# One core: the first image's MLP up-projection placed inside the last attention step of a vision tower

## Chip, cores and metric

The kernel runs on one core of one Trainium2 chip. The metric is the device time of one execution in microseconds (us), the median of several runs. Engines go by the profile's names: PE (matrix products), DVE (vector), ACT (scalar functions), POOL (second vector engine), SP (DMA issue).

## What is computed

A Haar wavelet tokenizer turns 8 images of 256 x 256 into 256 tokens of width 256 each; a class token is put ahead of every image. Then come one attention block with an MLP and one mixture-of-experts layer. The part that the change touches:

```python
q_f = jax.nn.elu(jnp.einsum('bhnd,hdf->bhnf', q, proj)) + 1.0
k_f = jax.nn.elu(jnp.einsum('bhnd,hdf->bhnf', k, proj)) + 1.0
kv = jnp.einsum('bhnf,bhnd->bhfd', k_f, v)
attn = jnp.einsum('bhnf,bhfd->bhnd', q_f, kv)
z = 1.0 / (jnp.einsum('bhnf,bhf->bhn', q_f, k_sum) + EPS_ATTN)
x = residual + (attn * z[..., None]) @ w_out.T + b_out      # heads merged
x = _layernorm(x, gamma, beta)
h = jax.nn.gelu(x @ w1.T + b1, approximate=False)           # up-projection, 256 -> 1024
x = x + h @ w2.T + b2                                       # down-projection
```

Attention is linear: 16 heads of width 16 with 64 features each, no score matrix. The class rows run through the same layers.

## The kernel before

All work is cut by image g (0 to 7); an image's 256 tokens are T = 2 tiles of 128 rows. Each engine runs a program of its own, written out by hand, and semaphores join them (a semaphore's name stands in the order pieces below as "waits ..."). So the order on an engine is the order in the code, and an instruction that waits holds back everything behind it on that engine.

On PE, `attention_step(g)` (L1996) is a row of pieces for three images: `key_features(g)`; two `qk(g+1)`, with the two `attend(g-1)` between them; `query_features(g)`; `key_values(g)` (32 matmuls that write 34 columns each); `att_T(g-1)` (4 transposes); `values(g+1)`; `out_rows(g-1)` (output projection). `attend` is 16 matmuls of 34 columns for each of the two tiles. Image 7 is the last, so its step has no qk and no values. `hidden` (L2115) is the up-projection in 4 units of 4 matmuls of 256 columns, `mlp_out` the down-projection in two halves, `x1_T` (L2045) the 4 transposes ahead of `hidden`. After step 7, L2161 to L2176 hold image 0's MLP and the rest of image 7's attention: x1_T(0), attend(7) twice, two units of hidden(0), att_T(7), the other two units, out_rows(7), class_attend, mlp_out(0), x1_T(1), mlp_out(0), class_T. Then `routing_step(1)` starts with hidden(1).

The features of an image are 8 banks. For each, PE writes a bank (key features banks 0 to 3, query features 4 to 7), DVE takes the negative part (L1129), ACT does Relu (L1561) and Exp (L1562) of `bank_out`, and POOL adds the two (L780, semaphore f_sum). attend(g) waits for all 8 sums of its image (f_sum 8g+8) and for `kvbd`, the assembled key-value blocks (DVE L1157).

`attended` (L520) gives the second attend of images 6 and 7 a PSUM bank of its own, so that it needn't wait until DVE has read the first (attention_rows, L1091). On ACT the Gelu of `hidden` (L1628) needs another function table than Exp, and a table load (ACT_TABLE_LOAD) stands where the function changes. DVE's x1_rows (L1083) adds the residual to out_rows' result, class_rows (L1175) finishes the class rows' attention, and the small reduce at L1327 sets sel_ready, for which PE waits ahead of routing_step(1).

## Time and profile before

| what | us |
|---|---|
| runs | 721.48, 722.02, 723.03; median 722.02 |
| the profiled execution: its own time | 721.75 |
| its span | 720.0 |
| PE busy in the span | 683.8 (95%) |
| DVE, ACT, POOL busy | 346.0, 296.0, 294.8 |

Span times start at the first profiled instruction; 1.75 us of the profiled execution lie outside the span. PE is busy almost throughout, so what matters is when PE waits and at which clock it runs. The column PEclk of the profile gives the granted clock of TensorE: 1.00 is 2.4 GHz, 0.50 is 1.2 GHz. A matmul's row in the timeline gives its start and duration; since matmuls overlap at their ends, a piece's price is best taken from its start to the start of the next.

### The profile page before, as it was taken

What the parts mean: (1) busy time and instruction counts of PE and PEld (TensorE: products, weight loads), DVE (VectorE), ACT (ScalarE), POOL (GpSimd) and SP (SyncE); (2) the same over time, 40 slices, a digit from 0 to 9 for tenths busy, and PEclk for the clock granted to TensorE, in tenths of its full rate; (3) what the DMA queues carried; (4) which work ended last, traced back from release to release, by engine and by line L of the source; (5) the groups of instructions that cost most, each with busy time, mean ns of one, the idle gap of its engine ahead of it and who ended that gap; (6) DMA issues with size and microseconds to landing.
All of it is one profiled execution on the core that took longest, in us unless ns stands there. A gap on an engine that the chain in (4) does not pass through costs nothing.

```text
span 720.0 us, 14608 instructions
## 1 busy us (share of the span) xinstructions
PE 683.8 (95%) x4592; PEld 605.2 (84%) x4593; DVE 346.0 (48%) x1041; ACT 296.0 (41%) x764; POOL 294.8 (41%) x323
## 2 busy tenths in 40 slices
PE   5689999999999999999999999999999999999993
PEld 4558889998887877888888788999999999999993
DVE  7776666664524544565474545333333333333230
ACT  3326556665432455344534343242424333333330
POOL 6224667776651533635351352232323232323231
PEclk9779999999679999999999999999999999999997
DMA  7649998000000794001121372222221212122210
GB/s 209 231 86 273 298 306 245 0 0 2 1 1 0 267 377 133 32 15 46 47 82 38 105 252 31 44 32 42 32 42 22 41 28 38 23 36 37 37 22 0
DMA packets 53743, 63.98 MB, mean 89 GB/s; under 512 B 6484, under 2 KB 49384, under 8 KB 53576
## 3 DMA queue, kind: packets, MB, share of 16 engines
q1 hardware_dynamic: 43336, 51.55, 24.7%
q0 software_dynamic: 7872, 8.65, 7.1%
q10 hardware_dynamic: 2496, 3.28, 1.4%
q8 instruction: 22, 0.36, 0.2%
q14 instruction: 17, 0.14, 0.1%
HBM read 31.01 MB, written 31.38 MB: 87 GB/s over the span
## 4 chain that ended last, share of the span: by engine, by line
PE 78%; DVE 7%; SPq 4%; DMA 3%; issue 3%; POOL 2%; ACT 1%; DVEq 0%; POOLq 0%; ACTq 0%
PE bank L1735 74%; SPq L576 3%; PE bank L2256 1%; DMA out_tokens<-dense,slot_ids 1%; SPq L580 1%; DVE small L551 1%; DMA out_tokens<-h 1%; POOL small L572 1%; SPq L656 1%; POOL arena L780 1%; PE bank L1771 1%; DVE arena L1020 1%; PE bank L1865 1%; DVE dense L564 1%; DMA arena<-in_x 1%
## 5 line engine op out<-in xcount | busy, mean ns | idle before, releaser
L1735 PE MATMUL bank<-arena,dense 128*128 (+2 forms) x1408 | 306.4, 389 | 1.1 <-ACT arena L1529 0.8
L1735 PEld LDWEIGHTS bank<-arena,dense 128*128 128x128 f32 (+1 forms) x1408 | 246.5, 192 | 37.0 <-ACT arena L1628 2.9
L1704 ACT ACTIVATE dense<-bank,small 128x128 f32<-128x128 f32 x320 | 91.5, 368 | 182.2 <-PE bank L1735 182.1
L873 POOL DMA_INDIRECT out_tokens<-dense,slot_ids x40 | 84.5, 2112 | 198.4 <-DVE dense L1438 196.3
L1735 PEld LDWEIGHTS bank<-dense 128*128 128x128 f32 x1280 | 149.0, 192 | 2.0
L1735 PE MATMUL bank<-dense 128*128 128x128 f32 x1280 | 149.5, 275 | 0.0
L1735 PE MATMUL bank<-dense,arena 128*128 128x256 f32 (+2 forms) x688 | 106.8, 355 | 1.1 <-ACT arena L1542 0.7
L780 POOL TENSOR_TENSOR arena<-arena 128x512 f32<-128x512 f32 x64 | 80.3, 1279 | 41.0 <-ACT arena L1562 41.0
L1735 PEld LDWEIGHTS bank<-dense,arena 128*128 128x128 f32 (+2 forms) x688 | 82.8, 188 | 16.9 <-issue 4.5
L1628 ACT ACTIVATE arena<-bank,small 128x256 f32<-128x256 f32 x128 | 53.8, 472 | 81.6 <-PE bank L1735 81.4
L1735 PE MATMUL bank<-arena 128*128 128x34 f32 (+7 forms) x756 | 82.0, 303 | 3.9 <-ACT arena L1628 1.6
L1735 PEld LDWEIGHTS bank<-arena 128*128 128x128 f32 (+4 forms) x756 | 75.0, 178 | 12.4 <-ACT arena L1628 3.6
L1416 DVE COPY dense<-arena 128x2048 f32 x40 | 55.1, 1378 | 60.6 <-PE bank L1735 55.0
L1561 ACT ACTIVATE arena<-bank 128x512 f32<-128x512 f32 x64 | 38.5, 602 | 38.7 <-DVE arena L1129 38.7
L1427 DVE COPY small<-dense 128x1 f32 x40 | 6.2, 154 | 87.9 <-DMA out_tokens<-dense,slot_ids 86.5
L571 POOL TENSOR_SCALAR small<-small 128x2 f32<-128x2 f32 (+1 forms) x28 | 6.2, 222 | 86.1 <-DVE small L555 86.0
L1562 ACT ACTIVATE arena<-arena 128x512 f32<-128x512 f32 x64 | 40.7, 636 | 0.0
L1129 DVE TENSOR_SCALAR arena<-bank 128x512 f32<-128x512 f32 x64 | 39.6, 681 | 2.3 <-PE bank L1735 1.9
L1434 DVE TENSOR_TENSOR dense<-bank,x 128x256 f32<-128x256 f32 x40 | 17.0, 425 | 41.4 <-PE bank L1735 40.2
L831 POOL DMA_INDIRECT routed_rows<-arena,place x20 | 19.9, 994 | 26.3 <-DVE place L1282 21.7
L1590 ACT ACTIVATE arena<-bank,small 128x256 f32<-128x256 f32 x16 | 8.2, 561 | 31.9 <-PE bank L2053 31.9
L572 POOL TENSOR_TENSOR small<-small 128x2 f32<-128x2 f32 (+1 forms) x28 | 19.3, 691 | 2.4
(252 smaller groups left out, 561.8 us busy)
## 6 DMA issues: line engine op xcount, KB each, us to landing
routed_rows<-x SPq DMA_DIRECT2D x8, 2385.0 KB, 24.1
arena<-in_L_ffn_w SPq DMA_DIRECT2D x13, 1024.0 KB, 12.5
dense<-routed_rows SPq DMA_DIRECT2D x40, 132.5 KB, 2.1
arena<-in_L_ffn_w ACTq DMA_DIRECT2D x3, 1024.0 KB, 10.4
arena<-in_x SPq DMA_DIRECT2D x4, 512.0 KB, 6.6
arena<-in_L_attn_w SPq DMA_DIRECT2D x2, 1024.0 KB
h<-arena SPq DMA_DIRECT2D x16, 128.0 KB, 3.6
out_tokens<-h SPq DMA_DIRECT2D x16, 128.0 KB, 2.3
```

Of the source, the lines that this page charges most:

```text
L572: pool.tensor_tensor(rstd[0:n, 0:tiles, :], rstd[0:n, 0:tiles, :], neg_half[0:n, 0:tiles, :], ALU.pow).then_inc(answered, 1)
L576: eng.dma_start(experts[:, e, 0:KD * HID].rearrange("p (k n) -> p k n", k=KD), t["L0_ffn_w1"][e].rearrange("(k p) n -> p k n", p=P)).then_ ...
L780: pool.tensor_tensor(dst, dst, lin[i % 4], ALU.add).then_inc(f_sum, 1)
L831: pool.indirect_dma_start(out=xs_d[:, :], out_offset=bass.IndirectOffsetOnAxis(ap=idx, axis=0), in_=(c_pay if tail else rows_of(g, par))[0 ...
L873: pool.indirect_dma_start(out=sums[:, :], out_offset=bass.IndirectOffsetOnAxis(ap=slot_ids[par][:, 0:1], axis=0), in_=y[par], in_offset=No ...
L1129: dve.tensor_scalar(feature_rows(par, i), psF[i % 4][:, :], 0.0, None, ALU.min).then_inc(f_neg, 1)
L1416: dve.tensor_copy(w1now[par].rearrange("p k n -> p (k n)").rearrange("p (o n) -> p o n", o=1), experts[:, bass.ds(e, 1), 0:KD * HID]).then ...
L1561: act.activation(lin[i % 4], psF[i % 4][:, :], ACT.Relu).then_inc(f_read, 1)
L1562: act.activation(feature_rows(par, i), feature_rows(par, i), ACT.Exp).then_inc(f_exp, 1)
L1628: ins = act.activation(dst[:, 2 * i + m, 0:n], psF[i % 2][:, m * IMG:m * IMG + n], func, bias=bias[:, 2 * i + m:2 * i + m + 1])
L1704: act.activation(hT[par][:, k, :], psUP[par][c][:, P * m:P * m + P], ACT.Silu, bias=b1now[par][:, k:k + 1]).then_inc(hT_sb, 1)
L1735: return pe.matmul(out, lhsT, rhs, start=start, stop=stop, **kw)
```

## The change

Step 7 of PE, ACT, and in part of DVE, is no longer `attention_step`; its pieces are written out together with image 0's MLP. On PE (L2161 on): key_features(7), x1_T(0), attend(6) first half, unit 0 of hidden(0), attend(6) second half, query_features(7), units 1 and 2, key_values(7), att_T(6), attend(7) first half, unit 3, attend(7) second half, out_rows(6), half of mlp_out(0), att_T(7), class_attend, the other half of mlp_out(0), x1_T(1), out_rows(7). The units of hidden(0) write the two banks psL in place of psF. All attends go through one bank, psX, and wait until DVE has read the one before. class_T moves behind unit 1 of hidden(1). On DVE the moments and the normalization of image 0 move from step 7 to step 6, x1_rows(6) and class_rows come ahead of x1_rows(7), and the reduce that sets sel_ready comes behind x1_rows(7). On POOL one reciprocal root moves from step 7 to step 6. On ACT, Gelu units stand between the feature banks of image 7.

```diff
-        def attended(g, j):
-
-            return psL[1] if j and isinstance(g, int) and g >= B - 2 else psX
-
         def relay(eng, b, j, done):
...
                         root(pool, link, P, T, t_var, t_root, g + 4, t_mv[1 - par], t_rstd[1 - par])
-                    if i == 4 and isinstance(g, int) and g == B - 1:
+                    if i == 4 and isinstance(g, int) and g == B - 2:
                         root(pool, link, P, T, x_var, x_root, 1)
...
                     token_stats(g + 3, 1 - par)
-                if peeled and g == B - 1:
+                if peeled and g == B - 2:
                     dve.wait_ge(x1_ready, 1)
...
                     dve.tensor_copy(c_qw[:, :, 0], c_qf).then_inc(c_done, 1)
-                if peeled and g == B - 1:
+                if peeled and g == B - 2:
                     norm_x1(0, 0, True)
-                if not peeled or g >= 1:
+                if not peeled or 1 <= g < B - 1:
                     x1_rows(g - 1, 1 - par)
...
             norm_x1(1, 1)
+            x1_rows(B - 2, 0)
+            class_rows()
             dve.wait_ge(pads_stored, 16 * E)
...
             x1_rows(B - 1, 1)
-            class_rows()
             dve.wait_ge(x1_ready, B)
...
-            def hidden(g, first_use, func, bias, dst, n, units=range(4)):
+            def hidden(g, first_use, func, bias, dst, n, units=range(4), banks=psF):
                 for i in units:
...
                     for m in range(2):
-                        ins = act.activation(dst[:, 2 * i + m, 0:n], psF[i % 2][:, m * IMG:m * IMG + n], func,
+                        ins = act.activation(dst[:, 2 * i + m, 0:n], banks[i % 2][:, m * IMG:m * IMG + n], func,
                                              bias=bias[:, 2 * i + m:2 * i + m + 1])
...
+
+            def first_hidden(i):
+                hidden(0, 0, ACT.Gelu, b1T, gT, IMG, range(i, i + 1), psL)
+
+            def last_bank(i):
+                bank_of(B - 1, 1, i)
             x1_T(0, 0)
-            hidden(0, 0, ACT.Gelu, b1T, gT, IMG, range(0, 2))
+            for i in range(0, 4):
+                last_bank(i)
+            first_hidden(0)
+            for i in range(4, 8):
+                last_bank(i)
+            first_hidden(1)
+            first_hidden(2)
+            att_T(B - 2, 0)
+            first_hidden(3)
             att_T(B - 1, 1)
-            hidden(0, 0, ACT.Gelu, b1T, gT, IMG, range(2, 4))
             x1_T(1, 1)
-            act.wait_ge(cattT_ps, 1)
-            act.copy(c_attT[:, :, :], psT[:, 0:KD * B].rearrange("p (k n) -> p k n", k=KD)
-                     ).then_inc(cattT_sb, 1)
+
+            def class_T():
+                act.wait_ge(cattT_ps, 1)
+                act.copy(c_attT[:, :, :], psT[:, 0:KD * B].rearrange("p (k n) -> p k n", k=KD)
+                         ).then_inc(cattT_sb, 1)
...
                 hidden(g, 8 * g - 4, ACT.Gelu, b1T, gT, IMG, range(1, 2))
+                if g == 1:
+                    class_T()
                 if g > 2:
...
                 if not isinstance(g, int) or g >= 1:
-                    pe.wait_ge(att_ready, T * g - (1 if isinstance(g, int) and g == B - 1 else 0))
+                    pe.wait_ge(att_ready, T * g)
                 for m in range(PAIRS):
...
                     pe.wait_ge(kvbd_ready, g + 1)
-                elif attended(g, j) is psX:
+                else:
                     pe.wait_ge(att_ready, T * g + 1)
-                else:
-                    pe.wait_ge(att_ready, T * g)
-                    pe.wait_ge(v_sb, B)
                 for m in range(PAIRS):
-                    ins = mm(attended(g, j)[:, m * PW:(m + 1) * PW], qf[par][:, m % 4, m // 4, j * P:j * P + P],
+                    ins = mm(psX[:, m * PW:(m + 1) * PW], qf[par][:, m % 4, m // 4, j * P:j * P + P],
                              kvbd[:, bass.ds(g, 1), m, :].rearrange("p o n -> p (o n)"))
...
+            def first_hidden(i):
+                hidden(0, w1T, x1T[0], IMG, range(i, i + 1), psL)
+
+            pe.wait_ge(k_sb, B)
+            key_features(B - 1, 1)
             x1_T(0, 0)
+            attend(B - 2, 0, 0)
+            pe.wait_ge(x1T_sb, 1)
+            pe.wait_ge(x1_ready, B - 2)
+            first_hidden(0)
+            attend(B - 2, 0, 1)
+            query_features(B - 1, 1)
+            pe.wait_ge(v_sb, B)
+            first_hidden(1)
+            first_hidden(2)
+            key_values(B - 1, 1)
+            att_T(B - 2, 0)
             attend(B - 1, 1, 0)
+            first_hidden(3)
             attend(B - 1, 1, 1)
+            pe.wait_ge(m_sb, 3)
+            out_rows(B - 2, 0)
             pe.wait_ge(f_read, 8 * B)
-            pe.wait_ge(x1T_sb, 1)
-            hidden(0, w1T, x1T[0], IMG, range(0, 2))
+            mlp_out(0, 0, 0, 0)
             att_T(B - 1, 1)
-            hidden(0, w1T, x1T[0], IMG, range(2, 4))
+            class_attend()
+            mlp_out(0, 0, 1, 0)
+            x1_T(1, 1)
+            pe.wait_ge(x1_ready, B - 1)
             out_rows(B - 1, 1)
-            class_attend()
-            mlp_out(0, 0, 0, 0)
-            x1_T(1, 1)
-            mlp_out(0, 0, 1, 0)
-            class_T()
             pe.wait_ge(sel_ready, 1)
...
                 hidden(mlp_use, w1T, x1T[par], IMG, range(1, 2))
+                if g == 1:
+                    class_T()
                 if g > 2:
```

PE, from key_values(7) on (rows with two 128x34 entries of x7 are attend halves; 128x256 with attT_sb is out_rows; 128x128 with xh_ready is x1_T, the other 128x128 is att_T). Before:

```order
L1735 MATMUL bank<-arena 128x34 [waits att_ready,v_sb,f_sum]
L1735 MATMUL bank<-arena 128x34 x15
L1927 MATMUL bank<-small,arena 128x128 [waits xT_sb,att_ready]
L1927 MATMUL bank<-small,arena 128x128 x3
L1735 MATMUL bank<-dense,arena 128x256 [waits k_sb,attT_sb]
L1735 MATMUL bank<-dense,arena 128x256 x3
L2053 MATMUL bank<-small,dense 128x128 [waits attT_sb,xh_ready]
L2053 MATMUL bank<-small,dense 128x128 x3
L1735 MATMUL bank<-arena 128x34 [waits kvbd_ready,f_sum]
L1735 MATMUL bank<-arena 128x34 x7
L1735 MATMUL bank<-arena 128x34 [waits v_sb,att_ready]
L1735 MATMUL bank<-arena 128x34 x7
```

and with the change, where the lone 128x256 pair with m_sb is unit 3 of hidden(0):

```order
L1752 MATMUL bank<-arena 128x34 [waits att_ready,v_sb,f_sum]
L1752 MATMUL bank<-arena 128x34 x15
L1944 MATMUL bank<-small,arena 128x128 [waits xT_sb,att_ready]
L1944 MATMUL bank<-small,arena 128x128 x3
L1752 MATMUL bank<-arena 128x34 [waits kvbd_ready,f_sum]
L1752 MATMUL bank<-arena 128x34 x7
L1752 MATMUL bank<-arena,dense 128x256 [waits m_sb]
L1752 MATMUL bank<-arena,dense 128x256 x3
L1752 MATMUL bank<-arena 128x34 [waits att_ready]
L1752 MATMUL bank<-arena 128x34 x7
L1752 MATMUL bank<-dense,arena 128x256 [waits k_sb,attT_sb,m_sb]
L1752 MATMUL bank<-dense,arena 128x256 x3
```

out_rows(6) and x1_T(0) stood between att_T(6) and the attends of image 7; now the first attend follows att_T(6) directly, and one unit of hidden(0) parts the two.

ACT, the feature banks of image 7 (a pair of 128x512 rows with and without waits is one bank's Relu and Exp; 128x256 with m_ps is a Gelu unit). Before, from bank 4 to the first Gelu:

```order
L1561 ACTIVATE arena<-bank 128x512 [waits f_sum,f_neg]
L1562 ACTIVATE arena<-arena 128x512
L1561 ACTIVATE arena<-bank 128x512 [waits f_sum,f_neg]
L1562 ACTIVATE arena<-arena 128x512
L1561 ACTIVATE arena<-bank 128x512 [waits f_sum,f_neg]
L1562 ACTIVATE arena<-arena 128x512
L1542 COPY arena<-bank 128x512 [waits attT_ps]
L1561 ACTIVATE arena<-bank 128x512 [waits f_sum,f_neg]
L1562 ACTIVATE arena<-arena 128x512
L1590 ACTIVATE arena<-bank,small 128x256 [waits x1T_ps]
L1590 ACTIVATE arena<-bank,small 128x256
L1628 ACT_TABLE_LOAD
```

and with the change, from bank 2 on:

```order
L1555 ACTIVATE arena<-bank 128x512 [waits f_sum,f_neg]
L1556 ACTIVATE arena<-arena 128x512
L1555 ACTIVATE arena<-bank 128x512 [waits f_sum,f_neg]
L1556 ACTIVATE arena<-arena 128x512
L1628 ACT_TABLE_LOAD
L1628 ACTIVATE arena<-bank,small 128x256 [waits m_ps]
L1628 ACTIVATE arena<-bank,small 128x256
L1555 ACTIVATE arena<-bank 128x512 [waits f_sum,f_neg]
L1556 ACT_TABLE_LOAD
L1556 ACTIVATE arena<-arena 128x512
L1555 ACTIVATE arena<-bank 128x512 [waits f_sum,f_neg]
L1556 ACTIVATE arena<-arena 128x512
```

One table load stood behind all 8 banks; now one stands behind bank 3, a second inside bank 4, and a third follows bank 7.

PE, the end of the stretch up to hidden(1), the row with sel_ready (128x8 is class_T, 32x272 is class_attend, 128x256 with x7 or x8 is mlp_out). Before:

```order
L1735 MATMUL bank<-dense,arena 128x256 [waits k_sb,attT_sb]
L1735 MATMUL bank<-dense,arena 128x256 x3
L1735 MATMUL bank<-arena 32x272 [waits att_ready,c_done]
L1735 MATMUL bank<-arena 32x272 x7
L1735 MATMUL bank<-dense,arena 128x256 [waits m_sb]
L1735 MATMUL bank<-dense,arena 128x256 x7
L2053 MATMUL bank<-small,dense 128x128 [waits x1T_sb,attT_sb,xh_ready]
L2053 MATMUL bank<-small,dense 128x128 x3
L1735 MATMUL bank<-dense,arena 128x256 x8
L2034 MATMUL bank<-small,cx 128x8 [waits x1T_sb,catt_moved]
L2034 MATMUL bank<-small,cx 128x8
L1735 MATMUL bank<-arena,dense 128x256 [waits x1T_sb,m_sb,router_loaded,sel_ready]
```

and with the change:

```order
L1752 MATMUL bank<-arena 32x272 [waits att_ready,c_done]
L1752 MATMUL bank<-arena 32x272 x7
L1752 MATMUL bank<-dense,arena 128x256 x8
L2066 MATMUL bank<-small,dense 128x128 [waits x1T_sb,attT_sb,xh_ready]
L2066 MATMUL bank<-small,dense 128x128 x3
L1752 MATMUL bank<-dense,arena 128x256 [waits k_sb,attT_sb,x1_ready]
L1752 MATMUL bank<-dense,arena 128x256 x3
L1752 MATMUL bank<-arena,dense 128x256 [waits x1T_sb,m_sb,router_loaded,sel_ready]
```

out_rows(7) stood ahead of class_attend and both halves of mlp_out; now it is the last piece ahead of the row that waits for sel_ready.

## Rows read from the trace of the kernel before

**Rows 1.** The chain that ended last, share of the span by engine (page, part 4).

```profile
PE 78%; DVE 7%; SPq 4%; DMA 3%; issue 3%; POOL 2%; ACT 1%; DVEq 0%; POOLq 0%; ACTq 0%
```

**Rows 2.** Windows: us, busy by engine with instructions, PEclk, DMA share, GB/s.

```profile
93.42:185.57 92.15, 92.12 (x823) 83.32 (x821) 60.10 (x118) 53.68 (x104) 63.22 (x60) 1.00 0.35 98
185.57:202.64 17.07, 15.93 (x73) 13.85 (x73) 6.56 (x18) 6.82 (x14) 11.97 (x13) 0.50 0.00 1
...
206.06:209.47 3.41, 3.41 (x10) 2.79 (x10) 1.76 (x7) 0.00 (x0) 0.63 (x2) 0.50 0.00 0
```

**Rows 3.** PE timeline, loop step: start, duration, line, operands, count, idle before.

```profile
171.05 1.87 PE L1735 MATMUL bank<-arena 128*128 128x34 f32 x16
172.85 1.15 PE L1735 MATMUL bank<-arena,dense 32*128 32x256 f32 x16
174.02 3.73 PE L1735 MATMUL bank<-arena 128*128 128x34 f32 x32
177.59 0.64 PE L1927 MATMUL bank<-small,arena 128*128 128x128 f32 x4
```

**Rows 4.** PE timeline, step 7: attends, key_values(7), out_rows(6).

```profile
182.71 4.47 PE L1735 MATMUL bank<-arena 128*128 128x34 f32 x32
...
189.73 7.04 PE L1735 MATMUL bank<-arena 128*128 128x34 f32 x32 [0.47 <-POOL arena L780]
...
198.35 3.78 PE L1735 MATMUL bank<-dense,arena 128*128 128x256 f32 x8 [0.68 <-ACT arena L1542]
```

**Rows 5.** PE timeline: units 2 and 3, out_rows(7), class_attend, mlp_out, x1_T(1), class_T, hidden(1).

```profile
211.86 3.62 PE L1735 MATMUL bank<-arena,dense 128*128 128x256 f32 x16
215.31 1.89 PE L1735 MATMUL bank<-dense,arena 128*128 128x256 f32 x8
217.13 1.12 PE L1735 MATMUL bank<-arena 128*32 128x272 f32 x16
218.19 3.72 PE L1735 MATMUL bank<-dense,arena 128*128 128x256 f32 x16
221.74 0.60 PE L2053 MATMUL bank<-small,dense 128*128 128x128 f32 x4
...
225.73 0.28 PE L2034 MATMUL bank<-small,cx 8*128 8x8 f32 x2
225.95 7.17 PE L1735 MATMUL bank<-arena,dense 128*128 128x256 f32 x32
```

**Rows 6.** DVE timeline: end of attention_rows for the first half of attend(6).

```profile
185.69 0.43 DVE L1098 TENSOR_TENSOR arena<-bank,small 128x256 f32<-128x256 f32 x1
```

**Rows 7.** ACT timeline: banks 0 and 1 of image 7, a Gelu unit, x1_T(1)'s copy.

```profile
183.53 0.60 ACT L1561 ACTIVATE arena<-bank 128x512 f32<-128x512 f32 x1 [3.66 <-DVE arena L1129]
...
184.54 0.59 ACT L1561 ACTIVATE arena<-bank 128x512 f32<-128x512 f32 x1
...
209.89 0.84 ACT L1628 ACTIVATE arena<-bank,small 128x256 f32<-128x256 f32 x2 [4.66 <-PE bank L1735]
...
222.38 1.02 ACT L1590 ACTIVATE arena<-bank,small 128x256 f32<-128x256 f32 x2 [6.03 <-PE bank L2053]
```

**Rows 8.** ACT timeline, a table load later in the run and what follows it.

```profile
251.89 1.28 ACT L1617 ACT_TABLE_LOAD   x1
253.19 1.38 ACT L1617 ACTIVATE arena<-bank,small 128x8 f32<-128x8 f32 x8
```

**Rows 9.** POOL timeline: the sums of four feature banks.

```profile
184.72 4.95 POOL L780 TENSOR_TENSOR arena<-arena 128x512 f32<-128x512 f32 x4 [0.76 <-ACT arena L1562]
```

**Rows 10.** DVE timeline: x1_rows(7), the reduce for sel_ready, and mlp_out's second half.

```profile
217.41 0.69 DVE L1086 TENSOR_TENSOR x<-bank,arena 128x512 f32<-128x512 f32 x1 [6.88 <-PE bank L1735]
...
219.67 0.20 DVE L1327 TENSOR_REDUCE small<-small 128x8 f32<-128x32 f32 x1
...
225.84 0.42 DVE L1291 TENSOR_TENSOR dense<-bank,dense 128x256 f32<-128x256 f32 x1 [3.40 <-PE bank L1735]
```

**Rows 11.** PE timeline: the transposes of image 0 that end the chain from mlp_out.

```profile
234.46 0.66 PE L2062 MATMUL bank<-small,arena 128*128 128x128 f32 x4 [0.38 <-DVE arena L564]
```

More of the change, by code:

```diff
@@ L1093, in attention_rows @@
                 dve.wait_ge(attn_ps, T * g + j + 1)
-                src = attended(g, j)[:, 0:PAIRS * PW].rearrange("p (h d) -> p h d", h=HEADS)
+                src = psX[:, 0:PAIRS * PW].rearrange("p (h d) -> p h d", h=HEADS)
                 d3 = den[:, j, :].rearrange("p (h o) -> p h o", o=1)
@@ L1551, in _, with bank_of @@
             act.wait_ge(c_done, 4)
+            def bank_of(g, par, i):
+                u = 8 * g + i
+                act.wait_ge(f_neg, u + 1)
+                after(act, f_sum, u - 3)
+                act.activation(lin[i % 4], psF[i % 4][:, :], ACT.Relu).then_inc(f_read, 1)
+                act.activation(feature_rows(par, i), feature_rows(par, i), ACT.Exp).then_inc(f_exp, 1)
             def attention_step(g, par):
@@ L1556, in bank_out @@
                 def bank_out(i):
-                    u = 8 * g + i
-                    act.wait_ge(f_neg, u + 1)
-                    after(act, f_sum, u - 3)
-                    act.activation(lin[i % 4], psF[i % 4][:, :], ACT.Relu).then_inc(f_read, 1)
-                    act.activation(feature_rows(par, i), feature_rows(par, i), ACT.Exp).then_inc(f_exp, 1)
+                    bank_of(g, par, i)
                 bank_out(0)
@@ L1583, in _ @@
                 attention_step(2 * it + 2, 0)
-            for g in range(B - 3, B):
+            for g in range(B - 3, B - 1):
                 attention_step(g, g % 2)
@@ L2025, in _ @@
                 attention_step(2 * it + 3, 1)
-            for g in range(B - 2, B):
-                attention_step(g, g % 2)
+            attention_step(B - 2, 0)
             def class_T():
@@ L2048, in x1_T @@
                 if isinstance(g, int) and g <= 1:
-                    pe.wait_ge(attT_sb, B - 1 + g)
+                    pe.wait_ge(attT_sb, B - 2 + 2 * g)
                 after(pe, x1T_sb, g)
@@ L2113, in class_router_sum, with hidden @@
                 mm(psLG[0:B, 0:E], c_lgT[:, :], sel).then_inc(c_lg_ps, 1)
-            def hidden(first_use, w, src, n, units=range(4)):
+            def hidden(first_use, w, src, n, units=range(4), banks=psF):
                 for i in units:
@@ L2120, in hidden @@
                         for k in range(KD):
-                            ins = mm(psF[i % 2][:, m * IMG:m * IMG + n], w[:, k, c0:c0 + P], src[:, k, 0:n],
+                            ins = mm(banks[i % 2][:, m * IMG:m * IMG + n], w[:, k, c0:c0 + P], src[:, k, 0:n],
                                      k == 0, k == KD - 1)
```

## The prediction

> **What bounds the kernel now.** I read the chain of waits first: PE carries 78% of it [rows 1], and DVE, the next, 7%. So time that PE saves in the stretch of the change should reach the end nearly whole. Second came the windows with the granted clock, since PE is slow there without waiting: from 185.57 to 202.64 us the clock is 0.50, that is 1.2 GHz, and again from 206.06 to 209.47 [rows 2]. PE is busy for 15.93 and 3.41 us of these, and half of that, 9.7 us, would not be there at 2.4 GHz. Third, the timeline shows what PE did when the clock fell: at 185.57 it was in the 32 matmuls of 34 columns that attend(6) runs in a row from 182.71, with no gap [rows 4]; the second fall came after attend(7), again 32 such matmuls without wide ones between them. In between, the clock rose during out_rows(6) and x1_T(0). Against that stands the loop: 92.15 us up to 185.57 ran at 1.00 [rows 2], though each step has attend, query_features, key_values and att_T in a row, about 7 us from 171.05 on [rows 3].
>
> So the place to look is 182.71 (key_features(7) done; the order is the same up to there) to 225.95, the start of hidden(1): 43.24 us.
>
> **Prices.** From start to next start at 1.00: attend 1.80 and key_values 3.57, query_features 1.17 [rows 3]; a unit of hidden 1.73 (two from 211.86 to 215.31), out_rows 1.82, class_attend 1.06, four transposes 0.44, a half of mlp_out 3.55 (like two units, taken from 218.19 to 221.74) [rows 5]. At 0.50: key_values' row is 7.04 and out_rows(6)'s 3.78 [rows 4]; less the 0.2 by which rows run into the next, 6.85 and 3.57, so an attend is 3.43 and a unit 3.57 as well.
>
> **What the change removes and adds on PE.** No matmul is added or removed; the same pieces stand in another order, 32.4 us of them at 1.00 without class_T. What can change is the clock and the waits.
>
> The new order, from 182.71 at 1.00: x1_T(0) 0.44, attend 1.80, unit 0 1.73, attend 1.80, query_features 1.17, units 1 and 2 3.45, key_values 3.57. That is 13.96, up to 196.67. There the old kernel was at 0.50 already and at 196.58, with four pieces less done. The waits in it are covered. Unit 0 needs the x1_T copy on ACT: that of x1_T(1) starts 0.64 behind PE's start (222.38 against 221.74) and takes 1.02 [rows 5, 7], so 184.4, ahead of 184.95. The second attend, which shares psX now, waits until DVE's attention_rows has read the first; that was at 186.1 before [rows 6], behind the same four negative parts, and is ahead of 186.68. The moved moments, normalization and root lie in step 6, behind work that PE does not wait for.
>
> From here a wide unit no longer parts narrow work: key_values(7), att_T(6) and attend(7) are 5.8 us of narrow matmuls and transposes. This is like the attends at 182.71, and I take the clock to fall in it, at the end of key_values.
>
> **First wait: attend(7) needs all 8 sums.** ACT: x1_T copy to 184.4; four banks at 1.01 (183.53 to 184.54) to 188.5; table load 1.30, Gelu 0.84 to 190.6; Relu 0.6, a second load 1.30, Exp about as Relu 0.6 to 193.1 [rows 7, 8]. Then POOL's last four sums at 4.95 for four [rows 9]: 198.1. PE arrives at 197.5 (att_T at 0.50, 0.87) and waits 0.6. Its bounds: zero, if the sums run as one row with ACT ahead, and 2.6, if both loads cost twice their row. I take 0.6, as the load's row is 1.28 and the next activation starts 0.02 behind it [rows 8]. The third load, behind bank 7, is hidden: unit 3 needs its Gelus only at 201.5.
>
> The Trainium skill ("ScalarE: Activation LUTs", What ACT_TABLE_LOAD costs) gives about 1283 ns for the load and about 1380 ns more of drain for each switch. By that, the two loads would add 2.76 us to the chain and the sum would end at 723.8. The trace agrees on the load and shows no drain behind it.
>
> **Then at 0.50:** attend(7) 3.43 to 201.5, unit 3 3.57 to 205.1, attend 3.43 to 208.5, out_rows(6) 3.57 to 212.1. As before, when the clock rose at the end of out_rows(6), I let it come back behind these wide matmuls, with 0.3 us still lost in mlp_out: 215.95. At 1.00: att_T, class_attend, the other half of mlp_out, x1_T(1), out_rows(7): 7.31, to 223.26.
>
> **Second wait: sel_ready.** The reduce now stands behind x1_rows(7), and that behind out_rows(7). x1_rows starts 0.28 after the piece behind out_rows (217.13, 217.41), takes 0.69, the reduce 0.20 [rows 5, 10]; with a hand-over about 1.25. Before, mlp_out covered it; now nothing does. Bounds 1.0 and 1.9 (if the reduce also waits for class_rows' last copies). hidden(1) starts at 224.5 instead of 225.95: 1.45 earlier.
>
> **What is given back later.** class_T (225.73 to 225.95, 0.22 [rows 5]) now lies behind unit 1. Image 0's chain on DVE, POOL and DVE from mlp_out to the next transposes starts at 225.84 and ends at 234.46, where PE already waited 0.38 [rows 10, 11]; now both adds come behind the reduce, so it starts some 0.4 behind hidden(1), not 0.1 ahead of it, and with class_T as cover PE waits about 0.3 longer. Narrow pieces between wide ones add starts, some 0.15. Together 0.7.
>
> Sum: 1.45 - 0.7 = 0.75 us less than the profiled execution's 721.75: **721.0**. That execution lies 0.27 under the median of the runs shown, so a median may come out that much higher.
>
> **The rivals.**
> 1. *The clock comes back early,* during unit 3. For it: the clock rose before after out_rows(6), and unit 3 alone is 4 wide matmuls as well. Against: out_rows(6) is 8 and had x1_T behind it. attend and out_rows(6) then cost 1.80 and 1.82 and mlp_out loses nothing: 1.63 + 1.75 + 0.3 = 3.7 less: **717.3**.
> 2. *It never falls.* For it: the 92.15 us of the loop [rows 2], with longer narrow rows. Then the 32.4 us run at 1.00 with waits of 1.0 and 1.25: hidden(1) at 217.4, 8.6 earlier, 7.9 net of the 0.7: **713.8**. Against: rows 4. The Trainium skill ("TensorE: Matmul & The Clock Gate", Why this matters for your kernels) ties drops of the clock to PE-idle gaps; by it this rival would hold, as PE hardly idles in the new order. The trace contradicts it: at 185.57 the clock fell with PE busy.
> 3. *It falls early as well,* in x1_T, attend, unit 0, attend, which are narrow but for one unit. For it: the fall at 185.57 lies there. One low stretch like 206.06 to 209.47 [rows 2] costs 1.7, of which the first wait absorbs 0.6: **722.1**; two such, 723.8.
> 4. *The sums come late: slower.* ACT's rigid order makes bank 4 wait behind image 0's Gelu and two loads; POOL adds nothing until then, and attend(7), with all of PE behind it, waits. If each load holds ACT for twice its row, 2.56 more: **723.6**. It decides for slower from about 2.2 us of lateness. Against it: the 0.02 behind the load [rows 8]; for it: no row shows a load between Relu and Exp.
>
> **Chances.** Main case 0.45 (rows 4 repeat in key_values, and the wide work behind is as thin as before), rival 1 0.27, rival 2 0.05, rival 3 0.12, rival 4 0.11. A measurement tells about 0.2%, 1.44 us, from no change. Faster by more: rivals 1 and 2, and 0.08 of the main case, whose waits and clock return are loose by about 1 us: 0.40. Slower by more: rival 4 and 0.03 of rival 3: 0.14. Same: 0.46. The range leaves out rival 2, and the far ends of 3 and 4: **716.8 to 723.3**, with rival 1 and its looseness below and the median's offset and half of rival 3 above. The main case alone has 719.8 to 722.4.
>
> **What would show it.** In the windows: 1.00 up to about 196, then one stretch of 0.50 of about 17 us; attend(6) and units 0 to 2 at full price; no second stretch. PE's wait ahead of attend(7), released by POOL's sums, near 0.6 us; its wait ahead of hidden(1), released by DVE's reduce, near 1.25. ACT: three loads of 1.28 with the next activation close behind. The prediction is wrong if the low stretch is under 12 or over 20 us, if a second one appears, or if the wait for the sums is over 2 us.

## The result

Over 22 runs of each, in turns on the same chips, the changed kernel takes 721.12 us in the median (715.79 to 722.46) and the kernel before 722.01 (720.90 to 727.05). The ratio is 0.9973, 95% interval 0.9960 to 0.9986, so about 1.9 us less (1.0 to 2.9); the medians lie 0.9 us apart, the means 1.9. The forecast was 721.0, range 716.8 to 723.3, with "no change" a little likelier than "faster". Measured is a small gain that is clear of zero; whether it exceeds the 1.44 us that the prediction named as the border of "faster" stays open, as the interval holds both sides.

The profiled execution took 722.37 us, span 720.6, which is above the median. It came to the end of key_features(7) at 184.85 us, 2.14 later than the execution before (182.71). PE's instructions up to there are the same, but the clock was at 0.50 for 27.3 us of them, against 23.9 in the execution before, which makes some 1.7 of the 2.14. So the two are compared from that point on. From there to hidden(1) the kernel before takes 43.24 us, the changed one 41.50; from hidden(1) to the end of the span 494.05 and 494.25.

The windows of the changed kernel, cut where the granted clock changes (us, busy by engine with instructions, PEclk, DMA share, GB/s):

```profile
184.85:201.60 16.75, 15.75 (x127) 14.47 (x123) 7.82 (x18) 15.77 (x28) 12.53 (x12) 1.00 0.00 1
201.60:215.26 13.66, 13.66 (x45) 11.87 (x45) 3.95 (x13) 0.97 (x3) 5.17 (x9) 0.50 0.00 0
215.26:226.35 11.09, 9.90 (x60) 7.70 (x59) 2.32 (x9) 1.61 (x3) 2.86 (x5) 1.00 0.01 2
```

One low stretch of 13.66 us is left of the two of 17.07 and 3.41 [rows 2]. PE's timeline (start, duration, line, operands, count, idle before) from x1_T(0) to image 0's next transposes:

```profile
185.04 0.66 PE L2066 MATMUL bank<-small,dense 128*128 128x128 f32 x4 [0.17 <-DVE dense L560]
...
195.48 3.66 PE L1752 MATMUL bank<-arena 128*128 128x34 f32 x32
198.97 0.64 PE L1944 MATMUL bank<-small,arena 128*128 128x128 f32 x4
200.44 2.60 PE L1752 MATMUL bank<-arena 128*128 128x34 f32 x16 [0.83 <-POOL arena L776]
202.84 3.76 PE L1752 MATMUL bank<-arena,dense 128*128 128x256 f32 x8
206.40 3.47 PE L1752 MATMUL bank<-arena 128*128 128x34 f32 x16
209.67 8.18 PE L1752 MATMUL bank<-dense,arena 128*128 128x256 f32 x24
217.69 0.60 PE L1944 MATMUL bank<-small,arena 128*128 128x128 f32 x4
...
223.27 1.89 PE L1752 MATMUL bank<-dense,arena 128*128 128x256 f32 x8
226.35 3.72 PE L1752 MATMUL bank<-arena,dense 128*128 128x256 f32 x16 [1.19 <-DVE small L1324]
230.00 0.29 PE L2047 MATMUL bank<-small,cx 8*128 8x8 f32 x2
...
235.18 0.66 PE L2075 MATMUL bank<-small,arena 128*128 128x128 f32 x4 [0.28 <-DVE arena L560]
```

Beside [rows 4, 5] this shows: 0.17 us of waiting at x1_T(0), 0.83 ahead of the first attend(7), released by POOL's sums, 1.19 ahead of hidden(1), released by the reduce, and 0.28 ahead of the transposes (0.38 in [rows 11]). attend(7)'s first half takes 2.40 from start to start, so the clock falls inside it.

ACT's table loads and their neighbours, and under them POOL's four last sums:

```profile
190.80 1.28 ACT L1628 ACT_TABLE_LOAD   x1
192.09 0.84 ACT L1628 ACTIVATE arena<-bank,small 128x256 f32<-128x256 f32 x2
192.82 0.60 ACT L1555 ACTIVATE arena<-bank 128x512 f32<-128x512 f32 x1
193.44 1.28 ACT L1556 ACT_TABLE_LOAD   x1
194.73 0.63 ACT L1556 ACTIVATE arena<-arena 128x512 f32<-128x512 f32 x1
```

```profile
195.44 4.95 POOL L776 TENSOR_TENSOR arena<-arena 128x512 f32<-128x512 f32 x4 [2.65 <-ACT arena L1556]
```

Each load lasts 1.28 us and the next activation starts 0.01 us behind it; the sums end at 200.39 and PE starts at 200.44.

### The profile page after: what moved, and what is told of

It reads as the page before. It is cut to its first block, busy times and chain, and to the rows that moved or that the text cites. A ratio compares the mean times of both kernels' runs of the same rounds, so it can differ in the third digit from the quotient of the medians.

```text
span 720.6 us, 14609 instructions
## 1 busy us (share of the span) xinstructions
PE 683.5 (95%) x4592; PEld 604.5 (84%) x4593; DVE 346.9 (48%) x1041; ACT 297.8 (41%) x766; POOL 294.9 (41%) x323
## 4 chain that ended last, share of the span: by engine, by line
PE 79%; DVE 8%; POOL 4%; issue 3%; ACT 2%; DMA 2%; DVEq 0%; POOLq 0%; ACTq 0%; another core or an unknown queue 0%; SPq 0%
PE bank L1752 74%; POOL arena L776 1%; PE bank L2287 1%; DMA out_tokens<-dense,slot_ids 1%; POOL routed_rows L827 1%; DVE dense L560 1%; POOL small L568 1%; PE bank L1788 1%; DVE small L547 1%; PE bank L1882 1%; DVE arena L1016 1%; DMA arena<-in_x 1%; ACT arena L1628 1%; PE bank L1944 0%; PE bank L2066 0%
## 5 line engine op out<-in xcount | busy, mean ns | idle before, releaser
L1752 PE MATMUL bank<-arena 128*128 128x34 f32 (+7 forms) x756 | 80.5, 301 | 4.3 <-ACT arena L1628 1.6
```

Of the source, the lines that this page charges most:

```text
L1752: return pe.matmul(out, lhsT, rhs, start=start, stop=stop, **kw)
```

## The experiments

All were timed in turns with the kernel before. For the reading of a single profile, the table counts from the end of key_features(7), as runs differ by some microseconds ahead of it. "Low" is the time at a granted clock of 0.50 between these two points, in that one profile. The ratios come from the runs taken in turns and are not the quotients of the medians.

| kernel | to hidden(1), us | low, us | median of runs, us | ratio to before, interval |
|---|---|---|---|---|
| before | 43.24 | 20.5 | 722.01 | |
| changed | 41.50 | 13.7 | 721.12 | 0.9973 (0.9960 to 0.9986) |
| e1_sel_early | 40.17 | 13.7 | 721.18 | 0.9976 (0.9960 to 0.9991) |
| e6_finish_first | 40.12 | 13.7 | 717.77 | 0.9929 (0.9906 to 0.9953) |
| e2_unit2_between | 34.85 | 0 | 714.23 | 0.9884 (0.9865 to 0.9904) |
| e4_tail_in_before | 44.20 | 17.1 | 723.00 | 1.0015 (1.0001 to 1.0028) |
| e10_unit0_behind | 39.80 | 10.3 | 720.28 | 0.9973 (0.9953 to 0.9993) |
| e3_one_table | 44.65 | 20.5 | 723.33 | 1.0013 (0.9999 to 1.0026) |
| e7_both | 33.51 | 0 | 712.40 | 0.9863 (0.9847 to 0.9878) |
| e9_values_first | 33.88 | 3.4 | 721.76 | 0.9989 (0.9976 to 1.0003) |
| e12_filler | 39.27 | 6.8 | 717.93 | 0.9944 (0.9927 to 0.9962) |
| e11_kv_last | 38.56 | 10.2 | 714.75 | 0.9886 (0.9862 to 0.9910) |

One caution holds for all of them. The changed kernel and seven of these kernels have the same loop ahead of step 7 on PE, and yet the last fall of the clock in it comes at 90.8 to 92.2 us in the profiles of e1, e2, e3, e6 and e12, and at 109.5 to 109.7 in those of the changed kernel, e7 and e10. So the order of the instructions alone does not fix where the clock falls, and the low stretches of one profile are one draw; where it matters, the times of the other runs are named.

My theory was: the gain is low-clock time, given back in part by new waits, and each of them can be moved by itself. The rivals were that the waits alone decide, that the end of the change brings the gain, or that the clock follows something other than the order of narrow and wide pieces (narrow: 34-column matmuls and transposes; wide: 256 columns).

**The wait ahead of hidden(1).** The reduce reads only a constant, so it can stand anywhere.

```diff
             class_rows()
+            dve.tensor_reduce(sel, ident.rearrange(...), AX_X, ALU.add).then_inc(sel_ready, 1)
             dve.wait_ge(pads_stored, 16 * E)
             dve.wait_ge(idle_stored, 16)
             x1_rows(B - 1, 1)
             dve.wait_ge(x1_ready, B)
...
-            dve.tensor_reduce(sel, ident.rearrange(...), AX_X, ALU.add).then_inc(sel_ready, 1)
```

> The changed kernel with the small reduce that sets sel_ready ahead of x1_rows(7). Theory (the wait moves): PE's 1.19 us wait ahead of hidden(1) goes to 0, but the two additions of mlp_out(0) on DVE still stand behind x1_rows(7), so image 0's chain to its next transposes starts only 0.15 us sooner; PE waits there some 1.3 us instead of 0.28. Time within 0.2 us of the changed kernel. Rival (the reduce alone holds PE): the transposes' wait stays near 0.3 and the time falls by 1.2 us.

PE's timeline of it, hidden(1) and the transposes:

```profile
224.98 3.62 PE L1752 MATMUL bank<-arena,dense 128*128 128x256 f32 x16
...
235.12 0.66 PE L2075 MATMUL bank<-small,arena 128*128 128x128 f32 x4 [1.69 <-DVE arena L560]
```

hidden(1) starts without a wait, and the transposes wait 1.69 us. From key_features(7) to them it is 50.3 us in both kernels, and the median is 721.18. The theory holds: the wait moved. The next kernel also takes x1_rows(7) out of image 0's way on DVE.

```diff
-            x1_rows(B - 1, 1)
-            dve.wait_ge(x1_ready, B)
+            dve.wait_ge(x1_ready, B - 1)
...
                 finish_rows(g - 1, 1 - par)
+                if g == 1:
+                    x1_rows(B - 1, 1)
```

> The changed kernel with the reduce early and x1_rows(7) behind image 0's whole finish on DVE. Theory (the wait moves): both PE waits, 1.19 us ahead of hidden(1) and 0.28 us at image 0's transposes, go to 0; the part from key_features(7) to those transposes is 1.4 to 1.5 us shorter than in the changed kernel. Rival (another wait comes in, for example at class_T or at x1_T(2)): less than 0.5 us shorter.

Both waits are gone. The transposes come 48.49 us behind key_features(7), 1.84 sooner than in the changed kernel, where 1.4 to 1.5 was expected; the low stretch is 13.7 us as before, so none of it is clock. The median fell by more, 3.35 us, over only six runs. The rest is not clock either: the mean granted clock of these runs is 0.964 to 0.968, that of the changed kernel's 0.964 to 0.974. In the profile, 1.1 us of it lies behind the transposes: 484.33 us from them to the end of the span, for 485.42 in the changed kernel (484.30 to 484.37 in the three later kernels with the same edit, 484.8 to 485.0 in e1, e2, e10 and e12 without it). What shortens that part stays open.

**The end of the change alone**, in the kernel before:

```diff
-            out_rows(B - 1, 1)
             class_attend()
             mlp_out(0, 0, 0, 0)
-            x1_T(1, 1)
             mlp_out(0, 0, 1, 0)
-            class_T()
+            x1_T(1, 1)
+            out_rows(B - 1, 1)
             pe.wait_ge(sel_ready, 1)
```

(class_T and class_rows are moved as in the change.)

> The kernel before with only the end of the change: class_attend, both halves of mlp_out, x1_T(1), out_rows(7) last, class_T behind unit 1 of hidden(1), class_rows ahead of x1_rows(7). Theory: this part costs by itself: a wait of about 1.2 us ahead of hidden(1) comes in, released by the reduce; class_T's 0.2 us only changes place; the time is 0.8 to 1.4 us above the kernel before, with the two low stretches of 17.1 and 3.4 us as they were. Rival (the gain of the change lies in its end): 0.5 us or more below the kernel before.

PE's timeline of it, key_values(7) and att_T(6):

```profile
190.20 7.04 PE L1739 MATMUL bank<-arena 128*128 128x34 f32 x32 [1.41 <-POOL arena L780]
197.05 1.09 PE L1931 MATMUL bank<-small,arena 128*128 128x128 f32 x4
```

The wait ahead of hidden(1) is 1.20 us, released by the reduce, and the median is 1.0 us above the kernel before. So the end brings no gain by itself; it costs about 1 us (0.1 to 2.0 by the interval), and the gain lies elsewhere. The first low stretch, which was expected to stay as it was, began later here, at 189.3, in the wait of 1.41 us ahead of key_values(7), and was 13.7 us long rather than 17.1.

**Where the clock falls.**

```diff
             first_hidden(1)
-            first_hidden(2)
             key_values(B - 1, 1)
             att_T(B - 2, 0)
+            first_hidden(2)
             attend(B - 1, 1, 0)
```

> The changed kernel with unit 2 of hidden(0) moved from ahead of key_values(7) to between att_T(6) and the first attend(7). Theory (narrow row makes the clock fall, and the sums come 0.8 us late): unit 2 covers the 0.83 us wait, and key_values(7), att_T(6), attend(7) no longer stand in one row; the low stretch of 13.7 us is shorter or gone, hidden(1) starts 0.8 to 7 us sooner. Rival A (the clock falls anyway, as the narrow share of the whole stretch is the same): low stretch 13.7 us again, hidden(1) 0.4 to 0.8 sooner. Rival B (unit 2 was what held the clock up through key_values): the fall comes some 3.4 us sooner and the low stretch is 17 us, hidden(1) 0.5 to 1.5 us later.

Windows and PE's timeline of it:

```profile
95.50:184.50 89.00, 88.97 (x796) 80.19 (x794) 59.37 (x117) 51.49 (x99) 61.57 (x59) 1.00 0.36 96
184.50:219.35 34.85, 32.66 (x229) 28.56 (x225) 14.08 (x40) 18.34 (x33) 20.61 (x24) 1.00 0.01 1
```

```profile
193.41 3.65 PE L1752 MATMUL bank<-arena 128*128 128x34 f32 x32
196.90 0.63 PE L1944 MATMUL bank<-small,arena 128*128 128x128 f32 x4
197.37 1.89 PE L1752 MATMUL bank<-arena,dense 128*128 128x256 f32 x8
200.10 1.97 PE L1752 MATMUL bank<-arena 128*128 128x34 f32 x16 [0.84 <-POOL arena L776]
201.91 1.97 PE L1752 MATMUL bank<-arena,dense 128*128 128x256 f32 x8
...
219.35 3.72 PE L1752 MATMUL bank<-arena,dense 128*128 128x256 f32 x16 [1.19 <-DVE small L1324]
```

From 95.5 us on the clock does not fall until 706 us, near the end of the span; attend(7)'s first half takes 1.81, and hidden(1) starts 6.65 us sooner. The median is 714.23, all five runs between 713.13 and 715.37. PE still waits 0.84 us for the sums: I had expected the unit to cover that wait, but a unit that only moves behind key_values leaves as much work ahead of the attend as before. With the same pieces in the stretch and the same waits, the place of one unit of 1.73 us decides over 13.7 us of low clock. Rivals A and B are out.

**Fewer table loads.** Same PE order as in e2_unit2_between, and on ACT:

```diff
-            first_hidden(0)
             for i in range(4, 8):
                 last_bank(i)
+            first_hidden(0)
             first_hidden(1)
             first_hidden(2)
```

> As e2_unit2_between, and on ACT all 8 feature banks of image 7 ahead of the three first Gelu units: one table load in place of three. Theory (a load costs its row of 1.28 us and no more, and order decides): the sums come 1.6 us sooner, so the 0.84 us wait at attend(7) goes, but unit 2 on PE now waits some 1.3 us for unit 0's Gelu to free its bank, so hidden(1) starts 0.2 to 0.6 us later than in e2_unit2_between. Rival (fewer table switches win): hidden(1) starts 0.5 us or more sooner.

```profile
183.75:196.92 13.17, 12.86 (x108) 11.79 (x104) 7.78 (x18) 10.30 (x19) 10.48 (x10) 1.00 0.00 1
196.92:217.40 20.48, 19.43 (x62) 16.82 (x63) 3.99 (x14) 3.87 (x10) 7.41 (x12) 0.50 0.00 0
217.40:228.40 11.00, 9.81 (x60) 7.65 (x58) 2.32 (x9) 1.60 (x3) 2.69 (x4) 1.00 0.01 2
```

```profile
192.66 3.66 PE L1752 MATMUL bank<-arena 128*128 128x34 f32 x32
196.15 0.64 PE L1944 MATMUL bank<-small,arena 128*128 128x128 f32 x4
197.97 3.78 PE L1752 MATMUL bank<-arena,dense 128*128 128x256 f32 x8 [1.19 <-ACT arena L1628]
201.55 3.46 PE L1752 MATMUL bank<-arena 128*128 128x34 f32 x16
...
228.40 3.72 PE L1752 MATMUL bank<-arena,dense 128*128 128x256 f32 x16 [1.19 <-DVE small L1324]
```

The sums are 1.5 us sooner (1.6 expected) and the wait at unit 2 is 1.19 (1.3 expected). But the clock falls inside that wait, at 196.92, and stays low for 20.5 us: hidden(1) comes 9.8 us later than in e2_unit2_between, not 0.2 to 0.6, and the medians lie 9.1 us apart. The order on PE is the same in both; the difference is 1.19 us without work right behind key_values and att_T, where the other has a wide unit at once. The theory had the waits right and missed what a wait at that place does to the clock.

**Two attends in a row.**

```diff
             attend(B - 2, 0, 0)
+            pe.wait_ge(v_sb, B)
+            attend(B - 2, 0, 1)
             pe.wait_ge(x1T_sb, 1)
             pe.wait_ge(x1_ready, B - 2)
             first_hidden(0)
-            attend(B - 2, 0, 1)
             query_features(B - 1, 1)
-            pe.wait_ge(v_sb, B)
+            pe.wait_ge(att_ready, T * (B - 1))
             first_hidden(1)
```

(The second half writes psL[1], and unit 1 waits until DVE has read it.)

> The changed kernel with unit 0 of hidden(0) moved from between the two halves of attend(6) to behind them; the second half goes to a bank of its own again, so that it doesn't wait. Theory (two attends in a row make the clock fall): the clock falls during or right behind attend(6), some 4 to 12 us sooner than in the changed kernel, and hidden(1) starts 1.5 to 5 us later counted from the end of key_features(7). Rival (what stands ahead of key_values(7) doesn't matter, the fall comes with attend(7)): the low stretch begins at the first attend(7) as in the changed kernel and hidden(1) starts within 0.5 us of its place.

PE's timeline of it, the two attends and what follows them:

```profile
185.62 4.59 PE L1756 MATMUL bank<-arena 128*128 128x34 f32 x32
190.01 9.08 PE L1756 MATMUL bank<-arena,dense 128*128 128x256 f32 x40
```

The clock falls at 188.13, 2.5 us into the two attends (185.62), without a wait; in the kernel before it was 2.9 us into them (182.71 to 185.57). So far the theory holds. But units 0 to 2 follow close behind, the clock is back at 194.96, and only 3.4 us of a second fall, at attend(7), are added: 10.3 us low in all. hidden(1) comes 1.7 us sooner than in the changed kernel, where 1.5 to 5 us later was expected. So an early fall need not be a longer one; here the wide units behind it are the likely reason, which this one profile does not prove. The twelve runs lie between 715.82 and 724.90, with the median 0.8 us below the changed kernel.

**Row or wait?** In the changed kernel a wait of 0.83 us stands in the narrow row. Unit 1 computed a second time ahead of the row takes that wait away:

```diff
             pe.wait_ge(v_sb, B)
+            for m in range(2):
+                for k in range(KD):
+                    mm(psL[1][:, m * IMG:(m + 1) * IMG], w1T[:, k, P * (2 + m):P * (3 + m)],
+                       x1T[0][:, k, 0:IMG], k == 0, k == KD - 1)
             first_hidden(1)
```

> The changed kernel with unit 1 of hidden(0) computed twice, ahead of units 1 and 2: 1.73 us of wide work more, so that PE reaches the first attend(7) behind the last sum and doesn't wait there. Theory A (a narrow row of key_values(7), att_T(6), attend(7), 5.8 us, makes the clock fall, with or without a wait in it): low stretch of 10 to 17 us as in the changed kernel, the wait of 0.83 us gone; from the end of key_features(7) to hidden(1) 42.0 to 43.5 us (41.5 in the changed kernel). Theory B (the wait right behind key_values and att_T is what lets the clock fall): no low stretch; 34.5 to 36.5 us in spite of the extra work.

```profile
197.07 3.65 PE L1752 MATMUL bank<-arena 128*128 128x34 f32 x32
200.56 0.63 PE L1944 MATMUL bank<-small,arena 128*128 128x128 f32 x4
201.52 3.60 PE L1752 MATMUL bank<-arena 128*128 128x34 f32 x16 [0.32 <-DVE arena L1153]
204.93 3.58 PE L1752 MATMUL bank<-arena,dense 128*128 128x256 f32 x8
208.34 1.87 PE L1752 MATMUL bank<-arena 128*128 128x34 f32 x16
```

The wait for the sums is gone; 0.32 us are left, in which attend(7) waits for kvbd from DVE. The clock falls all the same, at 201.37, in that short wait. So in this execution the wait for the sums is not what made it fall; that the 0.32 us have a part in it is not excluded. (In the kernel before and in e10_unit0_behind the clock fell in the midst of busy work, 2.9 and 2.5 us into two attends.) The clock is back after 6.8 us, less than theory A had, and the stretch to hidden(1) is 39.27 us, between the ranges of both theories. With 1.73 us of useless work the median is 3.2 us below the changed kernel. Nor is it known that the clock falls in every run: three of the six have a mean granted clock of 0.973, against 0.968 in the profiled one and 0.974 in the profile of e2_unit2_between, where it did not fall. So this kernel decides between A and B for one execution only.

**Both gains together.**

> e2_unit2_between and e6_finish_first together. Theory (clock and waits are separate): no low stretch behind key_features(7), neither wait at hidden(1) nor at image 0's transposes; the two gains add up: 1.4 to 1.6 us below e2_unit2_between, near 712.7. Rival (without the wait the clock falls elsewhere, or the gain of e6_finish_first was that of an earlier return of the clock): within 0.5 us of e2_unit2_between.

The edits are those of the two kernels. No low stretch, no wait at hidden(1) or at the transposes; hidden(1) comes 33.51 us behind key_features(7) and the median is 712.40, 1.8 below e2_unit2_between. This is the fastest kernel here: 9.5 us below the runs of the kernel before beside it (721.92), ratio 0.9863.

**The same remedy in the loop.** In e7_both the clock falls twice in the loop ahead of step 7 from 70 us on: at 75.6, behind key_values(0), and at 109.7, behind a key_values and att_T. First, values(g+1) ahead of key_values(g):

```diff
+                if not peeled or g + 1 < B:
+                    values(g + 1, 1 - par)
                 key_values(g, par)
                 if not peeled or g >= 1:
                     att_T(g - 1, 1 - par)
-                if not peeled or g + 1 < B:
-                    values(g + 1, 1 - par)
                 if not peeled or g >= 1:
                     out_rows(g - 1, 1 - par)
```

> e7_both, and in every attention step values(g+1), a wide piece, stands ahead of key_values(g) in place of behind att_T(g-1). Theory (a wide piece inside the narrow row keeps the clock up, here query_features, key_values and att_T of each step): the two low stretches of 3.4 us in the loop, near 75 and 92 us, go, 1.7 us each, and no new one comes: 2.5 to 3.5 us below e7_both. Rival (the falls in the loop have another cause, or values only moves the narrow row's end, key_values, att_T and out_rows' wait): both low stretches stay, time within 0.5 us of e7_both, or above it by a wait for the attT copy ahead of out_rows.

```profile
128.90 3.65 PE L1753 MATMUL bank<-arena 128*128 128x34 f32 x32
132.39 0.63 PE L1945 MATMUL bank<-small,arena 128*128 128x128 f32 x4
133.69 4.64 PE L1753 MATMUL bank<-dense,arena 128*128 128x256 f32 x40 [0.68 <-ACT arena L1540]
138.27 1.99 PE L1753 MATMUL bank<-arena,dense 128*128 128x256 f32 x8
```

The rival is right, and by more than it said. Now nothing covers the copy behind att_T: PE waits 0.68 us ahead of out_rows in every step from the second on, and the clock falls six times from 70 us on, at 75.4, 95.9, 133.4, 153.9, 191.5 and 208.5. Four of these (95.9 to 191.5) lie in that wait or within 0.4 us behind it; two other steps have the same wait and no fall. The last, at 208.5, lies in att_T(6) of step 7, where the order is that of e7_both. The median is 9.4 us above e7_both. Second, att_T(g-1) as well ahead of key_values(g):

```diff
+                if not peeled or g + 1 < B:
+                    values(g + 1, 1 - par)
+                if not peeled or g >= 1:
+                    att_T(g - 1, 1 - par)
                 key_values(g, par)
-                if not peeled or g >= 1:
-                    att_T(g - 1, 1 - par)
-                if not peeled or g + 1 < B:
-                    values(g + 1, 1 - par)
                 if not peeled or g >= 1:
                     out_rows(g - 1, 1 - par)
```

> e7_both, and in every attention step up to 6 values(g+1) and att_T(g-1) stand ahead of key_values(g), so that out_rows(g-1) follows key_values directly and the copy behind att_T is covered. Theory (e9_values_first fell at each step because 0.68 us of waiting followed key_values and att_T): no wait at out_rows, the narrow row is key_values alone between wide pieces, and no low stretch in the loop from 70 us on: 1.5 to 3.5 us below e7_both, near 709.5. Rival (narrow share of the step decides, or a new wait comes in at att_T for the copy of the tokens): low stretches in the loop stay, within 0.7 us of e7_both or above.

PE's timeline of it, attend(7)'s first half and unit 3:

```profile
197.44 1.97 PE L1753 MATMUL bank<-arena 128*128 128x34 f32 x16 [0.84 <-POOL arena L776]
199.25 2.93 PE L1753 MATMUL bank<-arena,dense 128*128 128x256 f32 x8
```

The wait at out_rows is gone, and the loop has one low stretch (90.9 to 94.3) in place of two, where none was expected. But in this execution the clock falls at 200.1, in unit 3, behind the 0.84 us wait and attend(7), and 10.2 us are low. The median is 2.4 us above e7_both, where 1.5 to 3.5 below was expected; the six runs are two at 711.11 and 711.95 and four from 714.68 to 715.81. Nothing behind step 6 was edited between e7_both and this kernel. So the order of e7_both alone does not keep the clock up there, as e9_values_first showed too. In the profiles of e2_unit2_between and e7_both it did stay up, and the times of their nine runs (713.13 to 715.37 and 711.51 to 713.00) spread too little for a stretch of 10 us in some of them, which would cost about 5; a shorter one is not excluded.

## Why the prediction was right, and where it was off

- *The clock is the main term, and PE's gain reaches the end.* Right. Half of PE's busy time at 0.50 was 9.67 us before and is 6.83 now: 2.8 us less. The waits in the stretch were 1.15 us [rows 4] and are 2.19, and class_T's 0.2 left it: 2.8 - 1.0 + 0.2 is 2.0. Measured is 43.24 - 41.50 = 1.74, forecast was 1.45. The 0.3 that are missing I put down to the starts of more and shorter pieces (0.15 in the forecast); no kernel here measures that alone.
- *key_values, att_T and attend(7) make the clock fall.* Borne out by e2_unit2_between, where one unit inside that row takes the whole low stretch away. But waits in or behind such a row count too (e3_one_table, e9_values_first), which the forecast had not, and with the wide unit in place the clock still fell near that place in e9_values_first and e11_kv_last. That it is the width of the matmuls, and not something else of these pieces, is argued: no kernel here changes the width alone. The prediction also read the second fall of [rows 2] as coming after attend(7) in the kernel before; it came inside it (206.06, with attend(7) from 202.71 to 206.35).
- *It falls at the end of key_values and lasts 17 us.* Mis-sized. It fell inside attend(7)'s first half, at 201.6, which is 199.5 on the scale of the sum (forecast 196.7), and lasted 13.7. att_T cost 0.64 up to the wait for 0.87, and the half attend 2.40 for 3.43. Against that, out_rows(6) and half of mlp_out took 8.02 (209.67 to 217.69) for 3.57 + 3.85, as the clock came back only at 215.26, well inside mlp_out.
- *Wait for the sums 0.6, for the reduce 1.25.* Measured 0.83 and 1.19. The sums came at 198.25 on the scale of the sum, for 198.1. PE began to wait at 197.47 for 197.5: what att_T cost less went for the most part into the missed wait at x1_T(0).
- *Table loads cost their row.* Right for each of the three loads: 1.28 us, and the next activation 0.01 us behind. By the Trainium skill ("ScalarE: Activation LUTs", What ACT_TABLE_LOAD costs) two switches would have added 2.76 us of drain; the trace shows none, and the sums came within 0.2 us of the sum without it. So rival 4 did not come in.
- *The waits in the first half are covered.* One was not: x1_T(0) waits 0.17 us for DVE's moved normalization. DVE's timeline in step 6:

```profile
182.80 2.18 DVE L560 TENSOR_SCALAR dense<-x,small 128x256 f32<-128x256 f32 x2
184.91 0.68 DVE L1082 TENSOR_TENSOR x<-bank,arena 128x512 f32<-128x512 f32 x1
```

  Two instructions that took 0.73 us together at their old place take 2.18 here, while POOL runs three sums that end at 184.84 (181.06, 3.78 long). The Trainium skill ("SBUF — State Buffer", SBUF: two separate sides) says of the port pair that DVE and POOL share that an instruction of one holds it whole and the other waits; the trace agrees, as each of the two ends about 0.15 us behind one of POOL's sums (183.71 behind 183.56, 184.98 behind 184.83). The move into step 6 was counted as free, and its price was hidden but for 0.17 us.
- *0.7 us given back later.* 0.3 measured: 8.51 us from hidden(1) to the transposes before, 8.83 now. The chain on DVE did start behind the reduce, but only 0.21 us behind hidden(1) (226.56 against 226.35), for 0.4, and it took 8.62 us to the transposes in both kernels. class_T and the pieces' own starts covered more than this delay, so PE waited 0.28 us, less than the 0.38 before and not 0.3 more. DVE's rows, to compare with [rows 10]:

```profile
225.37 0.69 DVE L1082 TENSOR_TENSOR x<-bank,arena 128x512 f32<-128x512 f32 x1 [4.52 <-PE bank L1752]
226.09 0.20 DVE L1324 TENSOR_REDUCE small<-small 128x8 f32<-128x32 f32 x1
...
226.56 0.41 DVE L1288 TENSOR_TENSOR dense<-bank,dense 128x256 f32<-128x256 f32 x1
```

- *Rival 2, no fall at all.* It did not happen here, but e2_unit2_between reaches it: 34.85 us to hidden(1) against the 34.7 of that rival (217.4 - 182.7). The Trainium skill ("TensorE: Matmul & The Clock Gate", Why this matters for your kernels) ties a drop to PE-idle gaps. The runs differ: the clock fell with no gap in e10_unit0_behind, inside the two attends, and stayed at 1.00 through gaps of 0.84 and 1.19 us in e2_unit2_between. In e3_one_table the fall did come in a gap, of 1.19 us, behind narrow work.
- *Rivals 1 and 3.* Neither happened in the profiled execution. e12_filler, where the clock was back 6.8 us behind its fall, at 208.2, in the course of unit 3, is rival 1 in another kernel.

So the number was right by terms that were partly off against each other: a low stretch that began later, against the missed wait at x1_T(0), a later return of the clock and a longer wait for the sums. That 721.12 lies so close to 721.0 is in part luck, as single runs of the changed kernel lie up to 5.2 us from the forecast.

## What to carry to other kernels

Where PE is busy and still slow, read the granted clock by stretches and look at what stands ahead of each fall: here the place of one wide piece inside a narrow row was worth 7 us, at the same work and the same waits. A wait of about 1 us right behind narrow work can cost much more than itself (e3_one_table), though not each time (two of six steps of e9_values_first show no fall), and here even an unneeded wide piece that took such a wait away paid (e12_filler). Take the times of several runs before a low stretch of one profile is put down to an edit. When one wait is taken away, follow the engine behind it to its next consumer before counting the gain.

## What the runs showed that was not expected

One wait of 1.19 us cost 9.8 us (e3_one_table against e2_unit2_between), nearly all of it clock. Extra work of 1.73 us made the kernel 3.2 us faster (e12_filler). And executions of the changed kernel differ by up to 6.7 us (715.79 to 722.46), with the mean granted clock of the run between 0.964 and 0.974; the fastest has the highest clock. As an estimate from these figures, that is 52 to 37 us at 0.50 in the whole span, which could make most of the difference; in which stretches it lies, only the profiled run shows.
